# Three additions of products per tile: from GpSimd instructions to transfers within SBUF that add to their destination

### What does this kernel compute?

```python
def _cin_layer(X0, Xi, W, b):                  # X0 (512, 39, 16), Xi (512, Fi, 16)
    Wr = W.reshape(H, F0_, Fi)                 # H = 128
    return jnp.einsum('hjk,bjd,bkd->bhd', Wr, X0, Xi) + b[None, :, None]
...
    for W, b in Ws:
        Xi = _cin_layer(X0, Xi, W, b)
        res.append(Xi.sum(axis=2))
    return jnp.concatenate(res, axis=1)
...
h = jnp.concatenate([z, dense_ctx], axis=1)
h = jnp.maximum(h @ W_top1 + b_top1, 0.0)
h = jnp.maximum(h @ W_top2 + b_top2, 0.0)
y = h @ W_top3
```

### What was edited?

ScalarE now writes the product of quad 2 straight into the half of `parts` that GpSimd used to fill, and the products of quads 4, 6 and 8 into three `prod` buffers per tile, all in the order in which `parts` is laid out. Each of those three buffers is then added to `parts` by a DMA issued from GpSimd, with an accumulating write, 128 partitions x 512 float32. Before each such transfer GpSimd waits for the product and until every earlier one has landed, also across tiles. The tile's two to six gathers are spread between the three.

```diff
-        prod = sb("prod", [128, 2, 4, 4 * H])
+        prod = sb("prod", [128, 2, SUM_TILE, 4 * H])
...
-        prod_sum = parts[:, :, 2:4].rearrange("p t a h i -> p t a i h")
+        prod_sum = parts[:, :, 2:4].rearrange("p t a h i -> p t (a h i)")
...
-            def pairs(p, i):
-                return prod[:, p, i, :].rearrange("p (a i h) -> p a i h", a=2, i=2)
+            def add_products(T, p, i):
+
+                pool.wait_ge(a_scaled, A_TILE * T + 3 + i)
+                need(pool, summed, 16 * (SUM_TILE * T + i))
+                nc.gpsimd.dma_start(prod_sum[:, p], prod[:, p, i, :], accum_op=ALU.add).then_inc(summed, 16)
...
-                    pool.wait_ge(a_scaled, A_TILE * T + 3)
-                    need(pool, x2_made, T - 1)
-                    nc.gpsimd.tensor_tensor(out=prod_sum[:, p], in0=pairs(p, 0), in1=pairs(p, 1),
-                                            op=ALU.add).then_inc(summed, 1)
-                    for i in (2, 3):
-                        pool.wait_ge(a_scaled, A_TILE * T + 2 + i)
-                        pool.wait_ge(summed, SUM_TILE * T + i - 1)
-                        nc.gpsimd.tensor_tensor(out=prod_sum[:, p], in0=prod_sum[:, p], in1=pairs(p, i),
-                                                op=ALU.add).then_inc(summed, 1)
-                    at = sum(GATHER_QUOTA[:T])
-                    for M, g in GATHER_ORDER[at:at + GATHER_QUOTA[T]]:
...
+                    at, ahead = sum(GATHER_QUOTA[:T]), GATHER_QUOTA[T]
+                    for i in range(SUM_TILE):
+                        add_products(T, p, i)
+                        for M, g in GATHER_ORDER[at + ahead * i // SUM_TILE:at + ahead * (i + 1) // SUM_TILE]:
...
                 else:
-                    need(act, summed, SUM_TILE * (T - 2) + 3)
-                    dst = prod[:, p, q // 2 - 1, :]
+                    if q == 2:
+                        need(act, x2_made, T - 1)
+                        dst = prod_sum[:, p]
+                    else:
+                        need(act, summed, 16 * SUM_TILE * (T - 1))
+                        dst = prod[:, p, q // 2 - 2, :]
+                    pairs = dst.rearrange("p (a h i) -> p a i h", a=2, i=2)
...
+                    to = dst[:, i * H:(i + 1) * H] if q == 0 else pairs[:, i // 2, i % 2, :]
+                    last = nc.scalar.activation(to, u[:, i * H:(i + 1) * H], ACT.Copy,
                                                 scale=x0t[:, par, t, j:j + 1])
...
-                dve.wait_ge(summed, SUM_TILE * (T + 1))
+                dve.wait_ge(summed, 16 * SUM_TILE * (T + 1))
```

More of the change, by code:

```diff
@@ L345, in body @@
                     p, m, t = tt % 2, tt // TILES, tt % TILES
-                    pool.wait_ge(a_scaled, A_TILE * T + 3)
-                    need(pool, x2_made, T - 1)
-                    nc.gpsimd.tensor_tensor(out=prod_sum[:, p], in0=pairs(p, 0), in1=pairs(p, 1),
-                                            op=ALU.add).then_inc(summed, 1)
-                    for i in (2, 3):
-                        pool.wait_ge(a_scaled, A_TILE * T + 2 + i)
-                        pool.wait_ge(summed, SUM_TILE * T + i - 1)
-                        nc.gpsimd.tensor_tensor(out=prod_sum[:, p], in0=prod_sum[:, p], in1=pairs(p, i),
-                                                op=ALU.add).then_inc(summed, 1)
-                    at = sum(GATHER_QUOTA[:T])
-                    for M, g in GATHER_ORDER[at:at + GATHER_QUOTA[T]]:
[L358 to L363, removed]
+                    at, ahead = sum(GATHER_QUOTA[:T]), GATHER_QUOTA[T]
+                    for i in range(SUM_TILE):
+                        add_products(T, p, i)
+                        for M, g in GATHER_ORDER[at + ahead * i // SUM_TILE:at + ahead * (i + 1) // SUM_TILE]:
+                            if g == 0 and M == EMBS:
+                                pool.wait_ge(f_x0_full, TILES)
+                            elif g == 0:
+                                need(pool, x0_in, 16 * STACK * (M - EMBS))
+                            gather(M, g, gathered[M % EMBS])
             nc.gpsimd.memset(eye[:], 1.0).then_inc(eye_set, 1)
@@ L452, in scale_quad @@
                 else:
-                    need(act, summed, SUM_TILE * (T - 2) + 3)
-                    dst = prod[:, p, q // 2 - 1, :]
+                    if q == 2:
[5 more added lines that the diff above has]
+                    pairs = dst.rearrange("p (a h i) -> p a i h", a=2, i=2)
                 u = p_u[(QUADS * tt + q) % RING]
                 for i, j in enumerate(QUAD_J[q]):
-                    last = nc.scalar.activation(dst[:, i * H:(i + 1) * H], u[:, i * H:(i + 1) * H], ACT.Copy,
+                    to = dst[:, i * H:(i + 1) * H] if q == 0 else pairs[:, i // 2, i % 2, :]
+                    last = nc.scalar.activation(to, u[:, i * H:(i + 1) * H], ACT.Copy,
                                                 scale=x0t[:, par, t, j:j + 1])
```

### Where does the old version spend its time?

The page is one execution under the profiler, slowest core; times in us unless marked ns, Lnnn a source line. Parts: engine busy times, 40 slices in busy tenths (PEclk is TensorE's granted clock), DMA queues, the critical chain, the costliest instruction groups (busy, mean ns, idle before and its releaser), DMA issues. The chain is left out here.

```text
span 675.4 us, 11303 instructions
## 1 busy us (share of the span) xinstructions
PE 655.2 (97%) x3070; PEld 523.7 (78%) x3070; DVE 557.0 (82%) x1558; ACT 440.8 (65%) x1449; POOL 463.6 (69%) x376
## 2 busy tenths in 40 slices
PE   7779899999999999999999999999999999999997
PEld 7668477777778877778787877777778877777877
DVE  4447799999995699999997589999998489999970
ACT  3436377777773677778674476877776377777761
POOL 6767388888875478787876368788887367444540
PEclk8859899999999999999999999999999999999999
DMA  6031471322131202213130300404040300400000
GB/s 217 10 85 49 122 245 35 102 67 69 45 90 48 86 5 56 79 32 104 28 108 17 102 18 18 117 17 118 7 127 10 111 17 7 124 3 6 1 1 1
DMA packets 38356, 42.25 MB, mean 63 GB/s; under 512 B 17823, under 2 KB 22548, under 8 KB 38165
## 3 DMA queue, kind: packets, MB, share of 16 engines
q1 hardware_dynamic: 32661, 40.23, 19.5%
q0 software_dynamic: 5632, 1.31, 1.9%
HBM read 8.84 MB, written 0.00 MB: 13 GB/s over the span
## 5 line engine op out<-in xcount | busy, mean ns | idle before, releaser
L457 ACT ACTIVATE prod<-p_u,x0t 128x128 f32<-128x128 f32 x1024 | 289.6, 374 | 110.3 <-PE p_u L806 103.8
L636 DVE SCALAR_TENSOR_TENSOR parts<-p_u,x0t,parts 128x128 f32<-128x128 f32 x1024 | 283.3, 340 | 47.8 <-PE p_u L806 46.6
L804 PE MATMUL p_u<-w1h,x1h 128*128 128x512 f32 (+1 forms) x640 | 290.6, 454 | 0.8 <-ACT x1h L438 0.8
L806 PE MATMUL p_u<-w1h,x1l 128*128 128x512 f32 (+1 forms) x640 | 251.9, 394 | 0.0
L805 PE MATMUL p_u<-w1l,x1h 128*128 128x512 f32 (+1 forms) x640 | 251.7, 393 | 0.0
L335 POOL DMA_INDIRECT emb<-table_in,idx_all x176 | 203.2, 1155 | 49.8 <-issue 47.7
L354 POOL TENSOR_TENSOR parts<-parts,prod 128x512 f32<-128x512 f32 x128 | 176.0, 1375 | 58.3 <-ACT prod L457 45.9
L804 PEld LDWEIGHTS p_u<-w1h,x1h 128*128 128x128 f32 x640 | 122.0, 191 | 38.6 <-issue 9.1
L805 PEld LDWEIGHTS p_u<-w1l,x1h 128*128 128x128 f32 x640 | 122.6, 192 | 36.1 <-issue 11.1
L806 PEld LDWEIGHTS p_u<-w1h,x1l 128*128 128x128 f32 x640 | 121.7, 190 | 26.4
L349 POOL TENSOR_TENSOR parts<-prod 128x512 f32<-128x512 f32 x64 | 83.3, 1301 | 83.2 <-ACT prod L457 79.7
(11 more groups left out here) (86 smaller groups left out, 393.5 us busy)
## 6 DMA issues: line engine op xcount, KB each, us to landing
fac_b<-xx SPq DMA_DIRECT2D x90, 234.0 KB
fac_a<-xx SPq DMA_DIRECT2D x45, 78.0 KB
emb<-table_in,idx_all POOLq DMA_INDIRECT x176
g_all<-w_in SPq DMA_DIRECT2D x3, 832.0 KB
w<-w_in SPq DMA_DIRECT2D x1, 2496.0 KB
xx<-xx SPq DMA_DIRECT2D x30, 78.0 KB
fac_b<-xx SPq DMA_DIRECT2D x15, 156.0 KB
bd<-x0t SPq DMA_DIRECT2D x120, 10.0 KB
```

Source lines behind the costliest of these rows:

```text
L457: last = nc.scalar.activation(dst[:, i * H:(i + 1) * H], u[:, i * H:(i + 1) * H], ACT.Copy, scale=x0t[:, par, t, j:j + 1])
L636: nc.vector.scalar_tensor_tensor(out=chain[i][:, p], in0=u[:, i * H:(i + 1) * H], scalar=x0t[:, par, t, j:j + 1], in1=add, op0=ALU.mult, o ...
L804: nc.tensor.matmul(u, xh, wh, start=True, stop=False)
L806: nc.tensor.matmul(u, xl, wh, start=False, stop=True).then_inc(u_full, 1)
```

### What were the times without the change?

| what | before |
| --- | --- |
| time, median of 3 | 672.82 us (672.01 to 673.6) |
| profiled execution, its own time | 677.42 us |
| its span in the profile | 675.4 us |
| TensorE (PE) busy | 655.2 us, 97% |
| VectorE (DVE) busy | 557.0 us, 82% |
| ScalarE (ACT) busy | 440.8 us, 65% |
| GpSimd (POOL) busy | 463.6 us, 69% |
| mean granted clock of TensorE | 0.98 |
| moved by DMA | 42.25 MB, mean 63 GB/s |

### Did it help?

Slower: a run takes 32.9% more time than it did.

The changed kernel took 897.34 us (892.36 to 900.25), the one before, on the same chips, 674.35 us (672.01 to 678.74): 1.3287 times as long, with a 95% interval of 1.3249 to 1.3325, or 223 us more. The forecast was 770 us with a range up to 890.

A forecast was written before the change was run, and what follows sets the result against it. TensorE, busy all of the 100 us from 200 on, was taken as the bound; a tile of 11.4 instead of 9.9 us, 64 x 1.5 us or 98 us more, gave about 770 us, 8 in 10 between 674 and 890.

The forecast's parts named there:

- The direction and the mechanism: Per tile: three serial round trips overrun 9.9 us, so the fold and TensorE fall behind; slower, chance 0.75.
- The undisturbed round trip: Each accumulating transfer, issue to landing: 1.0 + 1.3 to 1.6 + 0.9 to 1.7 us, 3.2 to 4.3, taken as 3.8.
- The round trip beside other transfers: Bursts of factor copies on the same DMA engines lengthen some round trips; no size of its own given.
- The time that a tile leaves: Some 630 us for 64 tiles, about 9.9 us each, 3.3 us per round trip; the chain makes it 11.4 us.
- a round trip of 3.2 us or less: Rival in the transfer chain: it fits and stays hidden, VectorE feeds TensorE sooner, about 669 us; faster, chance 0.13.
- What was removed: GpSimd's additions, about 1.3 us each, 4.1 us for three, are off the path; at most some relief for VectorE.
- the gathers would fit into the waits: GpSimd's gathers between the transfers fit into the chain's waits and cost nothing.

### Why was the prediction wrong, though its mechanism was right?

**Main cause.** The three accumulating transfers of a tile, and those of the next, go one after another, each issued only when the one before has landed. That makes 192 round trips in a row. With all three kept, at the same bytes and packets, but each to a destination and a semaphore of its own, the kernel took 699.69 us instead of 897.34: the serial order is worth 198 of the 223 us. 26 us over the kernel before remained, and in that run VectorE's fold of the sums still waited 28.8 us for transfers.

**The direction and the mechanism: right.** It was forecast that three round trips would not fit into a tile, and that the fold, and with it TensorE, would fall behind. After the change VectorE idles for 222.1 us ahead of its fold (0.5 us before), TensorE for 142.3 us ahead of the first matmul of its quads (0.8 us before), and GpSimd for 336.2 us for the landing of the transfer before.

**The undisturbed round trip: right.** It was put together from an issue of 1.0 us, a landing of 1.3 to 1.6 us and a transfer of 0.9 to 1.7 us, 3.8 us in all. It measured 3.85 us. The issue took 0.89 us, and the accumulating transfer took as much as 1.55 us of all 16 DMA engines, by its queue's 34.6% of the span less the gathers. The Trainium skill, in DMA: Bandwidth & Descriptors, "Anatomy of one DMA", gives 2.0 us plus bytes / 436,000 for a DMA issued by GpSimd. For 262,144 bytes that is an estimate of 2.6 us. With plain copies in the place of the accumulating transfers the trace agrees to within a quarter of a microsecond (2.84 us from issue to issue), while the accumulating one took 1.0 us more.

**The round trip beside other transfers: wrong, the largest miss.** The bursts of SyncE's copies were named as lengthening "some round trips", and the sum has no time for them: every round trip stood in it at 3.8 us. The mean of the 191 steps was 4.38 us, and the steps that ended with a landing were 95.2 us over 3.85 us each in sum. That is most of the 127 us by which the measured time lies above the 770 us. With SyncE's copies cut to an eighth of their columns the kernel took 860.71 us in one run, and this lengthening fell to 44.9 us, so about half of it hangs on the bytes of these copies. Some 17 us lie on the first 14 steps, before any copy was cut, one of over 11 us beside the load of 2,496 KB of weights. What makes up the remaining 28 us isn't shown.

**The time that a tile leaves: nearly right for this kernel, wrong as a threshold.** The chain was held against a mean of 9.9 us per tile, 3.3 us per transfer, and 64 x 1.5 us (which is 96, not the 98 that was written) gave the loss. Before, the 191 steps from GpSimd's first addition to its last took 619.9 us, 3.25 us each; 191 undisturbed round trips of 3.85 us take 735.4 us. That alone is 116 us. With 95.2 us of lengthening and 5.3 us for two products that weren't ready it is the 216 us that were lost on this stretch; 7 us more were lost before and behind it. A mean could serve here because the chain was always behind and never stood still in a long tile. But it was also said that a round trip of 3.2 us or less would stay hidden, and that failed. With an eighth of the bytes the undisturbed round trip was 2.7 us, and yet the kernel took 727.9 us: the mean step was 3.47 us, 89 us of it in sum from round trips lengthened beside other transfers, and 63 us from waits for products, the longest of them in long tiles. How the loss of 52 us divides between the two isn't shown. The tiles of the kernel before take from 7.3 us to 15 us and more, and such a chain is late in the short ones and can't work ahead in the long ones.

**What was removed: right.** It was said that GpSimd's additions were off the path. With the new layout, but with the additions done by GpSimd's instructions and the gathers behind them, the kernel took 674.51 us, as before (ratio 0.9986, 0.9954 to 1.0019). So ScalarE's direct and strided writes cost nothing that can be seen, and the loss is in the transfers and their order. That the gathers would fit into the waits held nearly: only 16 of the 191 issues came clearly later behind the landing than the usual 0.54 us, 6 us in all.

### What carries over to other kernels?

A DMA that stands in for an instruction is judged by its round trip, issue to landing, times the number of them in a row, and not by its bytes: here 1.3 us of GpSimd's arithmetic became 3.85 us at best, three in a row. Count it with the round trip that it has while other queues are busy: here that was the largest term that was missing. A mean stage will do where the chain is always behind; where it is close to fitting, hold it against the shortest stage too. If an accumulation must go through DMA, a destination of its own for each transfer took away 198 of the 223 us here. That run left the final sum out, so what the sum would cost then, by the engine that reads the parts or by another, was not measured.

### What did the runs show of the hardware?

An accumulating transfer within SBUF costs about twice what a copy of the same shape does. GpSimd's queue had 33,280 packets, 5,632 of them the gathers', so each of the 192 transfers took (33,280 - 5,632) / 192 = 144 packets, against 80 for the copies. It took 1.55 us of 16 engines against 0.73, and 3.85 us from issue to issue against 2.84. With an eighth of the bytes the packets stayed at 144, and it still took (0.128 x 722.4 - 0.019 x 675.4) / 192 = 0.41 us.

Gathers between GpSimd's additions slow VectorE. With the additions back to back VectorE's subtraction of two SBUF operands took 696 ns, with gathers between them 1,024 ns, and the kernel 690.22 us instead of 674.51; with no additions on GpSimd at all (the change) it took 680 ns. The Trainium skill, in SBUF — State Buffer, "Who interferes with whom", says that a VectorE instruction with two SBUF inputs contends with a GpSimd instruction that reads SBUF. The traces agree: with gathers between, 29 of 56 subtractions overlapped a GpSimd addition and took 1,343 ns in the mean, with the additions back to back 14 did, at 747 ns, and those that met none took 679 to 681 ns in both. So what else GpSimd does decides how often, and for how long, the two meet.

TensorE's clock follows the stalls. As a share of 2.4 GHz, the granted clock in the stretch from 200 to 300 us was 1.00 before and 0.95 after. In the changed kernel TensorE stood for 7.02 us until 408.53 us. From 408.5 to 411.5 us the granted clock was 0.50, its lower level of 1.2 GHz, and the first matmuls of two quads took 0.80 and 0.63 us instead of 0.39; from 415 us on it was 1.00 again. As the chain of transfers set the pace, this is a consequence of the loss; how much it adds wasn't measured by itself.
